# Ternary weights made by ScalarE alone, and the first group's transposes ahead of one embedding tile

**Profiler page.** The page is one execution under the profiler, slowest core; times in us unless marked ns, Lnnn a source line. Parts: engine busy times, 40 slices in busy tenths (PEclk is TensorE's granted clock), DMA queues, the critical chain, the costliest instruction groups (busy, mean ns, idle before and its releaser), DMA issues. The chain is left out here.

```text
span 183.9 us, 2239 instructions
## 1 busy us (share of the span) xinstructions
PE 138.6 (75%) x736; PEld 113.0 (61%) x736; DVE 147.9 (80%) x289; ACT 76.5 (42%) x126; POOL 77.1 (42%) x92
## 2 busy tenths in 40 slices
PE   7997998972996999995997498298359735920951
PEld 5886776752774678983675496198259724910930
DVE  0177456999997399795599998979999999889892
ACT  0654701562041413554671155459327544661120
POOL 4000121963055342164355198083839144029190
PEclk9999999998597899997899669969957985585599
DMA  5999970000000000000000000000200001100003
GB/s 185 277 295 411 303 210 0 0 2 0 4 0 0 0 4 0 0 0 2 0 2 4 0 0 2 0 0 0 66 4 0 0 0 45 29 0 0 5 25 99
DMA packets 4567, 9.07 MB, mean 49 GB/s; under 512 B 910, under 2 KB 3340, under 8 KB 4428
## 3 DMA queue, kind: packets, MB, share of 16 engines
q1 hardware_dynamic: 4256, 8.70, 15.7%
q10 hardware_dynamic: 300, 0.23, 0.5%
HBM read 7.71 MB, written 1.21 MB: 49 GB/s over the span
## 5 line engine op out<-in xcount | busy, mean ns | idle before, releaser
L495 PE MATMUL pair<-linT,xT 128*111 128x256 f32 (+1 forms) x132 | 32.6, 404 | 1.9 <-DVE xT L859 1.5
L495 PEld LDWEIGHTS pair<-linT,xT 128*111 128x111 f32 (+1 forms) x132 | 23.9, 185 | 8.5 <-ACT xT L690 2.3
L405 POOL TENSOR_TENSOR z<-x_flat,s_row 128x666 f32<-128x666 f32 (+1 forms) x12 | 17.9, 1520 | 18.5 <-ACT s_row L766 18.5
L725 ACT ACTIVATE y<-pair,cb_sb,cw_sb 128x333 f32<-128x333 f32 (+2 forms) x32 | 17.4, 598 | 16.1 <-PE pair L537 16.1
L537 PE MATMUL pair<-xq_hi,w1T 128*128 128x334 f32 (+2 forms) x64 | 19.5, 396 | 2.3 <-DVE xq_lo L942 2.3
L537 PE MATMUL pair<-xq_lo,w1T 128*128 128x334 f32 (+2 forms) x64 | 17.6, 365 | 0.0
L954 DVE SCALAR_TENSOR_TENSOR y<-pair,cw_sb,y 128x324 f32<-128x324 f32 (+2 forms) x32 | 15.1, 510 | 2.9 <-ACT x_flat L736 2.5
L513 PE MATMUL pair<-hnT,wk_sb 128*128 128x333 f32 (+2 forms) x32 | 13.6, 592 | 4.6 <-ACT hnT L695 4.6
L537 PEld LDWEIGHTS pair<-xq_hi,w1T 128*128 128x128 f32 x64 | 14.5, 260 | 3.0 <-DVE xq_lo L942 2.6
L902 DVE RECIPROCAL krec<-ksum 128x333 f32<-128x333 f32 (+2 forms) x8 | 15.8, 1988 | 0.0
L328 POOL TENSOR_TENSOR rstd<-var,minus_half 111x1 f32<-111x1 f32 x6 | 5.3, 886 | 24.1 <-DVE var L1078 24.1
(11 more groups left out here) (122 smaller groups left out, 295.0 us busy)
## 6 DMA issues: line engine op xcount, KB each, us to landing
x_flat<-in_x_dram SPq DMA_DIRECT2D x6, 576.0 KB, 11.8
z<-in_L_ffn_w_dram SPq DMA_DIRECT2D x1, 1024.0 KB, 12.3
y<-in_L_ffn_w_dram SPq DMA_DIRECT2D x1, 1024.0 KB, 14.2
out_dram<-o_sb SPq DMA_DIRECT2D x10, 96.0 KB, 1.7
lin_sb<-in_L_tok_W_lin_dram SPq DMA_DIRECT2D x1, 768.0 KB, 4.8
wk_sb<-in_L_attn_Wk_dram SPq DMA_DIRECT2D x1, 256.0 KB, 10.2
wv_sb<-in_L_attn_Wv_dram SPq DMA_DIRECT2D x1, 256.0 KB, 10.3
wq_sb<-in_L_attn_Wq_dram SPq DMA_DIRECT2D x1, 256.0 KB, 10.7
```

The source lines that it names most:

```text
L405: nc.gpsimd.tensor_tensor(z_of[f][:, 2 * i:2 * i + 2, :], act_of[f][:, 2 * i:2 * i + 2, :], s_row[:, :T[f]].unsqueeze(1).to_broadcast([P, ...
L495: last = nc.tensor.matmul(ps[:n, j % 2, :D], xT[:, k, FIRST[g] * L + t0:FIRST[g] * L + t0 + n], linT[:, k, :], start=(k == 0), stop=(k == ...
L725: nc.scalar.activation(y(f)[:, k, :], pair(("f1", f, i))[:, b, :T[f]], ACT.Identity, bias=cb_sb[:, k:k + 1], scale=cw_sb[:, k, 1:2]).then_ ...
```

**Timings so far.**

- median of three runs: 184.7 us
- the profiled execution's own time: 185.82 us
- its span, first to last instruction: 183.9 us
- busy, share of the span: DVE 147.9 us (80%), PE 138.6 (75%), POOL 77.1 (42%), ACT 76.5 (42%)
- mean granted clock of PE: 0.861 of full speed

**Reference program.**

```
h = patches(x) @ W_lin.T + b_lin, class token in front, + position_embeddings      (32, 37, 256)
n = layernorm(h)
V = n Wv;  K = exp(n Wk);  Q = sigmoid(n Wq)
S = cumsum(K * V) / (cumsum(K) + 1e-6)           # along the 37 tokens of an image
h = h + (S * Q) Wc
n = layernorm(h)
u = act_quant(n) @ weight_quant(w1).T            # w1 is 1024 x 256
u = silu(depthwise conv over 3 tokens of u + conv_b)
h = h + act_quant(u) @ weight_quant(w2).T        # w2 is 256 x 1024

weight_quant(w): scale = 1 / max(mean|w|, 1e-5);  clip(round(w * scale), -1, 1) / scale
act_quant(x):    127 steps to each token's largest magnitude
```

**Modification.** For w1 and w2 there are now two passes each, both on ACT: `round_weights` multiplies by the scale and adds `ROUND`, as L795 did for w2; `ternary_weights` subtracts `ROUND` as the bias and takes the sign, which makes -1, 0 or 1 of any integer, written as bf16. The five passes on DVE go. POOL fills one more small tile, `unround_sb`, at the start. The order on ACT around the first group's keys is written anew, and on PE the transposes of group 0 stand ahead of `embed(1, 1)`; the wait for the attention weights stays between `embed(1, 1)` and k.

```
@@ POOL, at the start
             nc.gpsimd.memset(round_sb[:, :], ROUND)
+            nc.gpsimd.memset(unround_sb[:, :], -ROUND)
@@ PE, ahead of the loop over the groups
             embed(1, 0)
             weight_sum()
+            to_channels(0, "hnT", hn, hn_ok, hnT_ps)
             embed(1, 1)
             pe.wait_ge(attn_w_in, 48)
-            to_channels(0, "hnT", hn, hn_ok, hnT_ps)
             project(0, "k", wk_sb, k_ps)
@@ ACT, ahead of the loop and in its first step
-            keys(0)
+            def round_weights(n, w_sb, r_d):
+                nc.scalar.activation(w_sb[:, :], w_sb[:, :], ACT.Identity, bias=round_sb[:, :],
+                                     scale=wscale[:, n:n + 1]).then_inc(r_d, 1)
+            def ternary_weights(w_sb, wqq, r_d, ok):
+                act.wait_ge(r_d, 1)
+                nc.scalar.activation(wqq[:, :, :].rearrange("p a b -> p (a b)"), w_sb[:, :], ACT.Sign,
+                                     bias=unround_sb[:, :]).then_inc(ok, 1)
+            evacuate(("hnT", 0), hnT_ps, 1, hnT(0), hnT_ok)
             act.wait_ge(small_ok, 1)
             act.wait_ge(wscale_ok, 1)
-            nc.scalar.activation(w2_sb[:, :], w2_sb[:, :], ACT.Identity, bias=round_sb[:, :],
-                                 scale=wscale[:, 1:2]).then_inc(w2r_d, 1)
+            round_weights(0, w1_sb, w1r_d)
+            keys_exp(0)
+            ternary_weights(w1_sb, w1q, w1r_d, w1q_ok)
+            round_weights(1, w2_sb, w2r_d)
             for g in range(G):
...
                 query_tanh(g)
                 if g == 0:
                     collect_x(1)
+                    ternary_weights(w2_sb, w2q, w2r_d, w2q_ok)
                     act.wait_ge(w1T_ps, 1)
@@ DVE: the three functions with L1052 to L1067, and their calls
-            round_up_weights()
             for g in range(G):
...
                     collect_second_bank(1, 0, KF)
-                    clip_up_weights()
...
-                    clip_down_weights()
```

More of the change, by code:

```diff
@@ L115, in vit_tower @@
         round_sb = sb("round_sb", [P, 1])
+        unround_sb = sb("unround_sb", [P, 1])
         warm = sb("warm", [P, 1])
@@ L1047, in second_moments @@
                 moments(g, h2, h2_ok, stats2, mv2, nmean2, var2, st2_ok, mv2_ok, var2_ok)
[L1049 to L1068, removed]
             def tile_moments(g, j):
```

**Forecast.** DVE was taken to bound group 0's steps; group 1's keys 3.0 us earlier plus 1.6 for their full clock make 4.6, taking the profiled 185.82 to 181.2 and the median 184.7 to 180.1 us, range 177.6 to 183.0.

**Outcome.** New time over old: 0.967, so faster.

The changed kernel takes **179.72 us** (median of four runs, 177.41 to 180.21) where the kernel before takes 184.8 in the same comparison; the ratio is 0.967, with a 95% interval from 0.957 to 0.978. The ratio is that of the means without the run of 180.21 us, which counts as slow because it lies over 1.5% above the fastest; the medians are of all four runs. The forecast was 180.1, in a range of 177.6 to 183.0. The profiled execution is that run of 180.21 us, with a span of 178.4, so 5.5 us less span than the profile before. DVE is busy 140.5 us (147.9 before), ACT 82.0 (76.5).

The account below looks back on a forecast made before the run.

Parts of the forecast that it names:

- DVE's passes were the pace: Group 0's steps, 35 to 58 us: DVE, busy 22.1 of 23 us, sets the pace and PE waits for its copies.
- The 3.0 us to group 1's keys: Group 1's keys on PE start at 54.2 instead of 57.23, 3.0 us earlier.
- The keys at full clock, 1.6: Group 1's keys on PE take 2.51 instead of 4.11 us, as one of two waits before them goes.
- w2's two passes on DVE, counted at nothing: Two DVE passes over w2, 1.22 us each, beside `attn_out(0)`: no gain counted, as the residual behind them needs that product.
- ACT's passes are covered: ACT ahead of group 0's tanh: added passes, the sign at 2.0 us, leave the tanh near 38, holding nothing up.
- The bound with a table load of 4.64: Rival, chance 0.11: the sign on ACT costs 4.64 us, the third tile starts 1.3 later; 181.4 or 183.0 us.
- The collision with POOL, 1.6 on the constant: DVE's small constant ahead of the sums runs in turn with POOL's regroupings and costs 1.6 us, until 37.6.
- the transposes' 0.8 us: Group 0's transposes ahead of `embed(1, 1)` on PE: k starts at 31.0 instead of 31.82, 0.8 us gained.
- The third tile at the lower clock: Group 1's third tile on PE stays at low clock; with the transposes of w1 6.13 us, `attn_out` at 49.8.
- Through to the end: From group 1's k on, the gain of 4.6 us is counted unchanged to the end of the kernel.
- Slower: Rival, chance 0.06: PE stays at the lower clock in group 1's v, q and group 2's tile; 2.8 slower, 187.5 us.
- no change: Rival, chance 0.05: the time comes back after 100 us, 4 to 5 us more there; about 184.7 us.

Follow-up runs that it names:

- 1: Kernel before with only group 0's transposes moved ahead of `embed(1, 1)`: 186.23 us against 185.43, ratio 1.005.
- 2: Changed kernel with group 0's transposes back behind `embed(1, 1)`, only the ternary passes moved to ACT: 178.61 us (ratio 0.961), again 177.53 (0.968).
- Kernel 3: Changed kernel with the last two passes over w2 back on DVE: 182.64 us, ratio 0.985.
- 6: Changed kernel with the sign pass over w1 made twice on ACT: 180.63 us, ratio 0.982.
- 8: Changed kernel with POOL's regroupings early and group 0's transposes back in their old place: 178.87 us, ratio 0.971.
- kernel 5: Changed kernel with POOL's three regroupings right behind the normalising of group 0's last tile: 177.41 us, ratio 0.959.
- kernel 7: Changed kernel with POOL's regroupings early and 12 idle-work matmuls ahead of group 1's third tile: 175.99 us, ratio 0.955.

**Why the prediction was right.**

- *DVE's passes were the pace.* Right, shown by 1 and 2: the transposes alone gain nothing, the ternary passes alone gain everything. The 3.0 us to group 1's keys came as 3.07, or 2.90 from the weights' sum on: the third tile starts 2.16 earlier, the tile and the transposes behind it take 0.20 longer, and from `attn_out` to the keys it is 0.94 less.
- *The keys at full clock, 1.6.* It came as 1.69. Kernel 3 shows what it hangs on: with the wait for the third tile's normalising back, the keys take 4.17 again.
- *w2's two passes on DVE, counted at nothing.* Wrong as a statement, though the sum did hold their worth: the wait for the third tile's normalising, which I dropped (5.26 to 4.4), and the keys' clock were both theirs. Kernel 3 gives 0.9 and 1.7 us for them, over half of the 4.6.
- *ACT's passes are covered.* Right; 2 us more there move nothing up to the third tile (6). The sign's price of 2.0 was 1.99, next to the row that I chose. The bound with a table load of 4.64 fell with it.
- *The collision with POOL, 1.6 on the constant.* The amount was right and the place wrong, so that the forecast of the copies (40.3 for 40.08) fits in part by luck. The constant slipped between two regroupings (0.20); the two sums were drawn out by 1.6 instead (4.34 where 2.75 are possible). The rows that I used showed passes with one input in SBUF; that the sums meet the same conflict was not seen. Therefore I also took the transposes' 0.8 us for a part of the gain. It isn't: DVE's product came earlier into POOL's regrouping (2, 8).
- *The third tile at the lower clock.* I took it again for the idle time around the last patches; it was so in this profile (5.43). In a second profile of the same kernel the tile took 4.31 and the keys came 1.3 earlier, so this term is in part luck: 26.87 behind the weights' sum in one execution, 25.58 in the other. With a wait of 0.50 ahead of the fifth bank it ran at full clock three times in four, with 2.10 never in three. That the length of the wait decides is likely, not settled, for kernel 5 had the short wait and 4.23. Further on, a wait of one length goes with either clock: ahead of group 2's keys PE waits 1.98 or 1.99 us in all twelve profiles, and these keys take 2.48 in four and 3.53 to 4.17 in eight. The two profiles of kernel 2, where the granted clock over the keys was 0.59 and 1.00:

```profile
79.04 4.17 PE L515 MATMUL pair<-hnT,wk_sb 128*128 128x333 f32 x8 [1.98 <-ACT hnT L697]
```

```profile
78.07 2.48 PE L515 MATMUL pair<-hnT,wk_sb 128*128 128x333 f32 x8 [1.98 <-ACT hnT L697]
```

- *Through to the end.* The forecast stopped at 4.6, the span fell by 5.5. Of the 0.9 more, 0.16 are in the two terms above and 0.74 came behind group 2's keys, where nothing was changed: 1.15 in the stretch to group 3's keys, less 0.41 after it. In that stretch DVE's quantising passes (L1013, then L1029) ran as

```profile
111.95 3.90 DVE L1013 TENSOR_SCALAR q<-z 128x592 bf16<-128x592 f32 x4
```

```profile
107.17 1.59 DVE L1029 TENSOR_SCALAR q<-z 128x592 bf16<-128x592 f32 x4
```

before and after, the same instructions; POOL's normalising of two tiles beside them (L356, now L358) took 1.10 before and 2.62 after, so the two engines hold each other up, one way round or the other. Two things sort the twelve profiles: whether group 2's keys run at the lower clock, and whether these passes take 3.9 us or 1.6. With neither delay the stretch takes 31.80 to 31.83 (three profiles), with one 32.39 to 33.24 (three), with both 34.25 to 34.94 (six). The kernel before has both, the changed kernel the slow keys alone in one profile (33.15) and neither in the other (31.83), kernel 2 both in one (34.70) and neither in the other (31.80). So the 1.15 needs no effect of the change; what decides in a given execution, and whether the change makes the short form more frequent, stays open.

- *Slower, and no change.* Neither came; after group 1's keys the clock was 1.00 up to group 2's.
- *What a measurement can tell.* I put it at 0.4 us. The four runs of the changed kernel lie 2.8 us apart and the interval of its ratio is 2% wide, so that 179.72 lies within 0.4 us of 180.1 is in part luck. And the bottom of the range took 0.7 for the constant's lower bound, which my own sum had at 1.3, without a reason.

**What to carry to other kernels.**

An elementwise pass is not priced by its own engine's speed: three passes on a full engine were replaced by two slower ones on one with room, and it paid by what waited behind them. Before pulling a step forward, look at what its consumer will meet there: pulled beside another engine's passes with which it runs in turn, and into a wait that lets PE's clock fall, it can give back all that it gained. Compare profiles from a common instruction near the change; the end of the span carries the luck of all later stretches.

**What the runs showed of the hardware.**

DVE's running sums (128 x 592, two inputs in SBUF) took 1.39 us alone and 2.54 beside POOL's regrouping, 1.80 beside POOL's addition to the tanh, and a POOL root of 111 x 1 numbers took 2.41 instead of 0.55 beside two DVE passes of 128 x 2048. Twelve matmuls without use in a wait of 1.5 us kept a tile at 2.81 us (kernel 7), which took 4.23 without them (kernel 5). A wait of 1.98 us was followed by 2.48 us for the same keys at a granted clock of 1.00 in one profile of kernel 2, and by 4.17 us at 0.59 in the other. The same kernel's runs on one chip spread from 177.77 to 181.55 us.
